# A fourth gather tile and another order of VectorE's work in the last stage of a two-layer graph network

## What was changed

The gathered rows get four tiles in turn instead of three, and POOL waits for the pair four back. In DVE's step, `parts` of the older pair comes first; it came last. The functions themselves are the same.

```diff
-        d.g = [tile(P, WIDE * GROW) for _ in range(3)]
+        d.g = [tile(P, WIDE * GROW) for _ in range(4)]
...
-                if s >= 3:
-                    eng.wait_ge(d.added, s - 2)
+                if s >= 4:
+                    eng.wait_ge(d.added, s - 3)
                 eng.sem_inc(d.go, 1)
                 for j in range(WIDE):
                     n = WIDE * s + j
                     eng.indirect_dma_start(
-                        d.g[s % 3][:, j * GROW:(j + 1) * GROW], None, gat_d[:, :],
+                        d.g[s % 4][:, j * GROW:(j + 1) * GROW], None, gat_d[:, :],
...
-                return d.g[g % 3].rearrange("p (j f) -> p j f", j=WIDE)
+                return d.g[g % 4].rearrange("p (j f) -> p j f", j=WIDE)
...
-                for lag, stage in ((5, scales), (1, tops), (4, sums), (4, moments), (2, parts)):
+                for lag, stage in ((2, parts), (5, scales), (1, tops), (4, sums), (4, moments)):
                     if 0 <= s - lag < PAIRS:
                         stage(s - lag)
...
-                    eng.matmul(d_bank(g, half)[:, :], ident[:, :], d.g[g % 3].rearrange("p (j f) -> p j f", j=WIDE)[:, js, 0:P], start=True, stop=False)
+                    eng.matmul(d_bank(g, half)[:, :], ident[:, :], d.g[g % 4].rearrange("p (j f) -> p j f", j=WIDE)[:, js, 0:P], start=True, stop=False)
```

## The program it belongs to

```python
m = jax.ops.segment_max(e, dst, num_segments=n)
p = jnp.exp(e - m[dst])
denom = jax.ops.segment_sum(p, dst, num_segments=n)
alpha = p / denom[dst]
msg = alpha[:, :, None] * xl[src]
out = jax.ops.segment_sum(msg, dst, num_segments=n).reshape(n, H * C) + bias
out_norm = jnp.sqrt(jnp.sum(jnp.square(out), axis=-1, keepdims=True))
msg_n = out / jnp.maximum(out_norm, NORM_EPS)
h_norm = jnp.sqrt(jnp.sum(jnp.square(h), axis=-1, keepdims=True))
gat_out = msg_n * h_norm * scale
return x + gat_out
...
x = _layernorm(x + _L1_gnn_ref(...), axis=-1)
```

## Baseline

| what | before |
|---|---|
| median of 3 runs | 3930.5 us (3930.38 to 3936.56) |
| the profiled execution: time, span | 3933.56 us, 3931.8 us |
| busy share: PE, DVE, ACT, POOL | 53%, 76%, 53%, 68% |
| gathers of the final stage (L646) over the whole run | 392, busy 388.9 us, idle before them 333.1 us |
| gathers from 3200 us on | 368, begun between 3200.4 and 3886.6 us |
| chain that ended last, shares | DVE 8%, DMA 4%, POOL 3%, issue 3%, PE 1% |

### Its profile

How to read it: one execution, slowest core, us unless ns; L and a number is a source line. 1 busy time by engine, 2 the same in 40 slices (tenths; PEclk the granted TensorE clock), 3 DMA queues, 4 the chain that set the end, 5 groups by cost and what they waited for, 6 DMA issues and landing times. The chain is left out here.

```text
span 3931.8 us, 60778 instructions
## 1 busy us (share of the span) xinstructions
PE 2081.7 (53%) x9450; PEld 1453.6 (37%) x9450; DVE 3006.7 (76%) x12862; ACT 2081.5 (53%) x6720; POOL 2685.2 (68%) x2654
## 2 busy tenths in 40 slices
PE   5888888888689998999983000000000023444333
PEld 4777666777556666666662000000000011111111
DVE  5777777777689989999885888888888845666556
ACT  1233233232289999999994333333333325565555
POOL 5777777777477777777764777777777755555542
PEclk9999999999799999999995555555555556677666
DMA  3444444444345444454443444444444434445443
GB/s 91 135 135 140 136 135 140 132 139 139 113 129 162 154 153 156 152 160 154 153 145 102 124 127 130 124 125 132 125 131 124 126 98 137 133 152 156 146 131 120
DMA packets 264931, 530.23 MB, mean 135 GB/s; under 512 B 58029, under 2 KB 60529, under 8 KB 264577
## 3 DMA queue, kind: packets, MB, share of 16 engines
q1 hardware_dynamic: 189169, 370.96, 27.8%
q0 software_dynamic: 75408, 156.24, 15.6%
HBM read 318.76 MB, written 208.20 MB: 134 GB/s over the span
## 5 line engine op out<-in xcount | busy, mean ns | idle before, releaser
L646 POOL DMA_INDIRECT arena<-gat_d,a_lasti x392 | 388.9, 992 | 333.1 <-issue 329.7
L1544 PE MATMUL bank<-c_fixm,onesq 128*128 128x128 f32 x8 | 2.0, 437 | 1044.3 <-DVE c_fixt L1114 1044.3
L617 POOL DMA_INDIRECT arena<-xl_d,srcs x392 | 394.7, 1007 | 147.0 <-issue 119.3
L690 ACT ACTIVATE arena<-arena,b_ln_nbias,b_ln_rstd 128x128 f32<-128x128 f32 x1176 | 473.2, 492 | 17.9 <-DVE b_ln_nbias L678 17.9
L617 POOL DMA_INDIRECT arena<-xr_d,dsts x392 | 393.0, 1003 | 119.5 <-issue 78.0
L553 POOL DMA_INDIRECT arena<-in_x,srcs x392 | 375.0, 957 | 142.9 <-issue 142.3
L558 POOL DMA_INDIRECT arena<-in_x,dsts x392 | 386.4, 986 | 119.5 <-issue 100.3
L586 POOL DMA_INDIRECT arena<-agg_d,a_lasti x392 | 373.9, 954 | 119.3 <-issue 98.7
L1559 PE MATMUL bank<-arena,ident 128*128 128x512 f32 x196 | 170.5, 967 | 464.1 <-DVE arena L1181 464.1
L1544 PEld LDWEIGHTS bank<-c_fixm,onesq 128*128 128x128 f32 x8 | 1.8, 329 | 1044.4 <-issue 1044.4
L1426 PE MATMUL bank<-ident,arena 128*128 128x128 f32 x1568 | 263.6, 293 | 231.1 <-DMA arena<-in_x,srcs 156.3
(11 more groups left out here) (207 smaller groups left out, 6720.1 us busy)
## 6 DMA issues: line engine op xcount, KB each, us to landing
state_d<-arena SPq DMA_DIRECT2D x98, 520.0 KB
gat_d<-arena SPq DMA_DIRECT2D x98, 272.0 KB, 2.6
agg_d<-arena SPq DMA_DIRECT2D x98, 256.0 KB
arena<-in_xT SPq DMA_DIRECT2D x98, 256.0 KB
arena<-in_x SPq DMA_DIRECT2D x98, 256.0 KB
x_d<-arena SPq DMA_DIRECT2D x98, 256.0 KB
xl_d<-arena SPq DMA_DIRECT2D x98, 256.0 KB
xr_d<-arena SPq DMA_DIRECT2D x98, 256.0 KB
```

What stands on the lines that cost most here:

```text
L617: eng.indirect_dma_start(buf[ring(s, GATHERED)][:, j * P:(j + 1) * P], None, tab[:, :], bass.IndirectOffsetOnAxis(ap=col[:, at_col + j:at_ ...
L646: eng.indirect_dma_start(d.g[s % 3][:, j * GROW:(j + 1) * GROW], None, gat_d[:, :], bass.IndirectOffsetOnAxis(ap=a.lasti[:, n:n + 1].bitca ...
L690: eng.activation(dst[:, j * P:(j + 1) * P], src[:, j * P:(j + 1) * P], ACT.Identity, bias=ln.nbias[:, j:j + 1], scale=ln.rstd[:, j:j + 1]) ...
```

## Measured

The edit saved 4.9% of the run time.

The changed kernel takes 3736.7 us (median of four runs, 3729.62 to 3740.35), against 3930.44 us for the kernel before, measured with it. The ratio is 0.951, 95% interval 0.948 to 0.9541: 194 us less. The profiled executions have spans of 3737.3 and 3931.8 us.

A forecast was written before the change was run, and what follows sets the result against it. POOL's gathers, held by a ring, were taken to bound the final stage. 42 pairs at about 10.7 us save 189 us, with pairs ahead 195 in all, from about 3932 us: forecast 3736 us, range 3712 to 3790.

The forecast's parts named there:

- The ring: Final stage: gather waits for PE's addition, PE for DVE's products, DVE for the next gather; POOL idle 15.2 us a pair.
- cuts the ring twice: Final stage: products no longer wait behind a newer gather, and gather s waits for pair s-4 instead of s-3.
- POOL without stops: Final stage: pair s-4 is added well before POOL has issued pairs s-3 to s-1, so POOL should never stop.
- POOL as the next limit: Final stage: after the change POOL's own pace remains, about 10.7 us a pair, still above DVE's 9.4.
- The rival, transfers too slow: Final stage: transfers at 154 GB/s would need about 195; otherwise time stays about 3932 us; chance within 0.2% 0.03, slower 0.02.
- POOL's pace, "about 10.7": Final stage: eight issues of 1.31 us give 10.5 us a pair; overlap with DVE's long products makes it about 10.7.
- The sum, "189 us" in 42 pairs: Final stage: 42 pairs take 449 us instead of 638.5, 189 us less; with pairs ahead of the window, 195 in all.

## Afterwards

### Why the prediction was right, and where its sum was off

**The main cause.** The final stage waited in a ring. POOL could not gather into a tile before PE had added the pair in it, PE waited for DVE's products, and DVE formed these only after the operations that need the next gather. One turn of the ring served two pairs. One such turn in the kernel before (start, duration, instruction):

```profile
3324.39 0.94 POOL L646 DMA_INDIRECT arena<-gat_d,a_lasti  x1 [10.81 <-issue]
...
3347.06 2.36 DVE L1181 TENSOR_TENSOR arena<-arena,d_ex 128x1024 f32<-128x1024 f32 x2
...
3357.06 1.30 POOL L646 DMA_INDIRECT arena<-gat_d,a_lasti  x1 [12.42 <-issue]
```

It took 32.7 us: 16.0 us from POOL's first issue to the landing (DVE went on at 3340.42), 9.0 us of DVE up to the end of the older pair's products, and 7.6 us until POOL went on, of which PE's addition is about 6.8. Not every turn was as long. The 13 that began between 3388 and 3553 us took 27.0 to 27.7 us, with a landing after 12.2 us in the one from 3415.88; over 42 pairs the mean is 30.4 us, 15.2 a pair. The change makes a turn serve more pairs, until POOL's own issuing is the limit: from 15.2 us a pair to 10.95, and 194 us less in the whole run of 49 pairs. With DVE's new order alone the kernel took 3744.1 us, with the fourth tile alone 3741.5 us, with both 3736.7 us, and 3930 to 3934 us with neither.

**The ring: right, and one opening was enough.** The forecast said that the change cuts the ring twice. It does, but the second cut bought no time that can be told from the spread. By the program's waits each half alone lets one turn serve three pairs, and both together four. From the turns of the kernel before that is an estimate of 30.4 / 3 = 10.1 us a pair on average with one half (10.9 for the turn above), at or just under POOL's own 10.95, and of 7.6 us (8.2) with both, which is only reserve. The reserve is seen in the chain that ended last (DVE, DMA and PE on it with one half, POOL almost alone with both), not in the time.

**POOL without stops: right for the ring only.** The forecast had POOL run without stops. With the change no pair's first gather in the stage waits longer than the regular 0.3 us for its tile, apart from the very first. But POOL still stopped three times for 4.3 to 6.6 us at other gathers, which the forecast did not have.

**POOL as the next limit: right.** With one gather of eight left out from the fifth pair on, the kernel took 3673.6 us, 63 us less, and DVE's 9.3 us a pair became the limit. With the loads of x1 (the nodes' own rows, a quarter of the bytes of a pair) left out from the third pair on, it took 3732.2 us, the same within the spread. The gathers' own transfers do not hold POOL either: in the changed kernel waits that ended with a landing come to 1.8 us in 41 pairs, none longer than a regular gap, and the median issue takes 0.94 us in the kernel before, in the changed one and in these two, at 149 to 221 GB/s. A row of POOL for a gather does not hold the movement of the data: where DVE waited for a pair in the kernel before, its landing came 1.5 to 6.0 us after the end of the last issue. The Trainium skill says the same of such rows in "Perfetto Trace Analysis", section "DMA Instruction — SWDGE (GPSIMD)": the profiled end is the end of writing descriptors. The trace agrees, by those landings. So POOL is occupied by issuing itself, as the runs above show, and not by the transfers.

**The rival, transfers too slow: it did not come.** The forecast's other way had gathers landing ever later if the transfers could not go at about 195 GB/s. They went from 149 to 194 GB/s between 3300 and 3640 us, and at 221 GB/s with seven gathers a pair.

**POOL's pace, "about 10.7": mis-sized, it is 10.95 us a pair.** Over 41 pairs the parts are: eight plain issues of 0.944 us with gaps of 0.305 us, 10.0 us; issues stretched beside DVE's long products, (333.0 - 328 x 0.944) / 41 = 0.57 us; other stops, (115.9 - 328 x 0.305) / 41 = 0.39 us. The forecast took 10.5 from the stage before (eight gathers at 1.31 us each) and added 0.2 for the stretched issues, and it had no other stops.

**The sum, "189 us" in 42 pairs: 10 too much, and the rest too little.** The forecast added 189 us for 42 pairs and some 6 us for the pairs ahead of them. At the 4.25 us a pair that were measured, 42 pairs give 178.6 us. From the first gather to the last the stage went from 718.9 us (3167.74 to 3886.6) to 530.5 us (3166.41 to 3696.9), 188.4 us less, so the seven pairs ahead of those 42 gave 9.8 us. The tail behind the last gather's issue went from 45.2 to 40.4 us, 4.8 less, which the forecast did not count, and the stage began 1.3 us earlier. Together that is the 194.5 us between the two spans. That the forecast of 3736 us came so close to the measured 3736.7 is thus partly luck: a pace set too short and a remainder set too small cancelled.

### What to carry to other kernels

When an engine waits for a buffer, follow the ring until it closes, add up one turn, and divide it by the pairs that are in flight: compare that with the time that each engine needs for a pair, gaps between its instructions included, and take the largest of these as the estimate of the new time. Add up more than one turn: here they ran from 27 to 34 us. A further buffer and an earlier place in the consumer's order are two ways to the same thing, so one may be enough; the second is worth its memory only if the ring is still as long as the next limit. After that the work of the limiting engine counts: here POOL, at 10.95 us a pair, with the following limit (DVE at 9.3 us a step) 15% away.

### What the runs showed of the hardware that was not expected

**A gather's issue beside DVE's products takes longer.** Most issues take 0.94 us. In the final stage of the changed kernel 39 rows are longer than 1.0 us, and all 39 begin while line 1181 runs, DVE's products of two SBUF tiles. The timeline:

```profile
3402.95 2.36 DVE L1181 TENSOR_TENSOR arena<-arena,d_ex 128x1024 f32<-128x1024 f32 x2
3403.20 1.80 POOL L646 DMA_INDIRECT arena<-gat_d,a_lasti  x1 [0.30 <-issue]
...
3405.30 0.94 POOL L646 DMA_INDIRECT arena<-gat_d,a_lasti  x1 [0.30 <-issue]
```

The issue takes 1.80 us, and the next one begins at 3405.30, where the two products end (3405.31). The Trainium skill, "SBUF — State Buffer", section "SBUF: two separate sides", has a port pair shared by DVE and GpSimd that is locked for a whole instruction, also by a DVE operation with two SBUF inputs if the GpSimd operation reads SBUF. The trace agrees only in part: the next issue waits for the products' end, but the stretched row ends 0.3 us before it (here at 3405.00), and no run took the products away from the gathers to test the cause. The stretch is 0.57 us a pair in the 41 pairs, and 26 us over the whole stage (396.3 us of issuing less 392 x 0.944).

**A stop every 112 gathers.** In the changed kernel POOL stops before the 114th, the 226th and the 338th gather of the stage:

```profile
3318.17 0.94 POOL L646 DMA_INDIRECT arena<-gat_d,a_lasti  x1 [4.31 <-issue]
...
3474.60 0.95 POOL L646 DMA_INDIRECT arena<-gat_d,a_lasti  x1 [6.59 <-issue]
```

```profile
3626.48 0.94 POOL L646 DMA_INDIRECT arena<-gat_d,a_lasti  x1 [5.88 <-issue]
```

Each is the second gather of a pair, where POOL waits for no semaphore. The stops stand before the same three gathers with DVE's new order alone (5.41, 4.50, 5.50 us), with the fourth tile alone (5.49, 4.07, 4.19 us) and without the x1 loads (5.32, 3.27, 5.58 us), at other times of the run. The kernel before has them too, where POOL waits much more for the ring (5.38, 2.26, 1.29 us). With seven gathers a pair two stops stand before the 223rd and the 335th gather, again 112 apart (2.09, 2.19 us), and none shows 112 earlier. So what recurs is the distance of 112 gathers, and not a point of the ring. What causes them was not tried and stays open; in the changed kernel they hold POOL for 16.8 us together.
